# Order of work ahead of the scores in a masked-attention kernel: bias-row sums, rounding of q, lower parts of key block 1

**Profiler page.** The page is one execution under the profiler, slowest core; times in us unless marked ns, Lnnn a source line. Parts: engine busy times, 40 slices in busy tenths (PEclk is TensorE's granted clock), DMA queues, the critical chain, the costliest instruction groups (busy, mean ns, idle before and its releaser), DMA issues.

```text
span 254.4 us, 2562 instructions; the slowest of 8 cores (231.7 to 254.4 us)
## 1 busy us (share of the span) xinstructions
PE 246.7 (97%) x1004; PEld 205.4 (81%) x1004; DVE 194.4 (76%) x212; ACT 116.7 (46%) x131; POOL 14.1 (6%) x15
## 2 busy tenths in 40 slices
PE   8999799999999999999999999999999999999991
PEld 8788588888888888888888888888888888888881
DVE  3589978684399877777787999977788999844764
ACT  3276676441375644443320865444444555530321
POOL 0002300000000000000000002200000000005022
PEclk9999998888888888888888888888888999999998
DMA  7999970008999859393500765061424000000013
GB/s 160 297 320 312 321 246 6 1 3 214 295 286 362 172 172 211 116 201 121 165 0 0 154 184 159 1 164 32 136 48 119 0 0 3 0 0 0 3 43 122
DMA packets 10429, 32.74 MB, mean 129 GB/s; under 512 B 817, under 2 KB 1201, under 8 KB 8370
## 3 DMA queue, kind: packets, MB, share of 16 engines
q1 hardware_dynamic: 10274, 32.45, 45.5%
q10 hardware_dynamic: 144, 0.13, 0.2%
HBM read 31.53 MB, written 1.05 MB: 128 GB/s over the span
## 4 chain that ended last, share of the span: by engine, by line
PE 91%; DVE 4%; POOL 2%; ACT 1%; issue 1%; POOLq 0%; DVEq 0%; ACTq 0%
PE bank L256 28%; PE bank L257 28%; PE bank L258 28%; PE bank L269 2%; POOL r_rows L499 2%; PE bank L277 1%; PE bank L281 1%; PE bank L285 1%; DVE q_l L550 1%; DVE q_bk L567 1%; DVE wk_l L521 0%; PE bank L266 0%; ACT bank L398 0%; DVE y L727 0%; DVE q_bk L563 0%
## 5 line engine op out<-in xcount | busy, mean ns | idle before, releaser
L256 PE MATMUL bank<-qp_h,hi 128*128 128x512 f32 x128 | 55.2, 431 | 1.6 <-DVE qp_l L574 1.6
L258 PE MATMUL bank<-qp_h,lo 128*128 128x512 f32 x128 | 55.1, 431 | 0.0
L257 PE MATMUL bank<-qp_l,hi 128*128 128x512 f32 x128 | 55.1, 431 | 0.0
L256 PE MATMUL bank<-p_h,hi 128*128 128x512 f32 x128 | 52.6, 411 | 0.0
L258 PE MATMUL bank<-p_h,lo 128*128 128x512 f32 x128 | 52.6, 411 | 0.0
L257 PE MATMUL bank<-p_l,hi 128*128 128x512 f32 x128 | 52.6, 411 | 0.0
L521 DVE TENSOR_TENSOR lo<-raw,hi 128x1024 fp32r<-128x1024 f32 x34 | 43.2, 1276 | 0.1
L444 ACT ACTIVATE mag<-t_s 128x1024 f32<-128x1024 f32 (+1 forms) x17 | 17.2, 1012 | 47.0 <-DVE t_s L585 47.0
L385 ACT ACTIVATE hi<-raw 128x1024 fp32r<-128x1024 f32 x34 | 35.3, 1046 | 6.9 <-DMA raw<-keyT_in 6.9
L585 DVE TENSOR_TENSOR t_s<-bank,adj_s 128x1024 f32<-128x1024 f32 (+1 forms) x17 | 19.7, 1159 | 23.5 <-PE bank L258 16.3
L460 ACT ACTIVATE p_h<-t_s 128x1024 fp32r<-128x1024 f32 (+1 forms) x17 | 17.2, 1009 | 40.2 <-PE bank L258 40.2
(11 more groups left out here) (94 smaller groups left out, 244.7 us busy)
## 6 DMA issues: line engine op xcount, KB each, us to landing
raw<-keyT_in SPq DMA_DIRECT2D x8, 1024.0 KB, 10.5
adj_s<-adj_in SPq DMA_DIRECT2D x8, 1024.0 KB, 9.3
raw<-value_in SPq DMA_DIRECT2D x8, 1024.0 KB, 7.2
xw_s<-xw_in SPq DMA_DIRECT2D x3, 512.0 KB, 8.5
wk_s<-Wk_in SPq DMA_DIRECT2D x4, 256.0 KB, 9.8
raw<-WmT_in SPq DMA_DIRECT2D x1, 1024.0 KB, 17.8
raw<-Wv_in SPq DMA_DIRECT2D x1, 1024.0 KB, 10.1
y<-x_in SPq DMA_DIRECT2D x1, 1024.0 KB, 8.3
```

What stands on the lines that cost most here:

```text
L256: pe.matmul(dst, ah, bh, start=start, stop=False, skip_group_check=True)
L257: pe.matmul(dst, ah, bl, start=False, stop=False, skip_group_check=True)
L258: return pe.matmul(dst, al, bh, start=False, stop=stop, skip_group_check=True)
```

**Old kernel.**

| what | value |
|---|---|
| time, median of 2 runs | 256.41 us (256.15 to 256.67) |
| profiled execution, its own time | 256.21 us |
| its span, slowest core (core 1) | 254.4 us |
| spans of cores 0, 1, 4, 5 | 254.2, 254.4, 253.5, 254.1 us at a mean granted clock of 0.877 to 0.879 |
| spans of cores 2, 3, 6, 7 | 234.7, 232.1, 231.7, 232.6 us at 0.988 to 1.000 |
| TensorE matmul busy | 246.7 us, 97% of the span |
| VectorE, ScalarE, GpSimd busy | 194.4 us, 116.7 us, 14.1 us |
| chain that ended last | TensorE 91%, VectorE 4%, GpSimd 2%, ScalarE 1%, issue 1% |

**Task.**

```python
def reference(x, adj, key, value, Wq, bq, Wk, bk, Wv, bv, Wm, bm):
    # N = 4096, D = 512, all float32
    q = x @ Wq.T + bq
    k = key @ Wk.T + bk
    v = value @ Wv.T + bv
    scores = jnp.einsum('nd,md->nm', q, k) / N ** 0.5
    s = scores * adj                                    # adj is 0 or 1
    s = jnp.where(jnp.abs(s) < 1e-05, -1000000000.0, s)
    prob = jax.nn.softmax(s, axis=-1)
    a = jnp.einsum('nm,md->nd', prob, v) @ Wm.T + bm
    return _layernorm(x + a, axis=-1)                   # eps 1e-5, no gain or shift
```

**Change tried.** Three moves, with the same instructions on the same data. VectorE makes the four sums of `q_bk` after the lower parts of q chunks 0 and 1, ahead of the lower parts of Wk and q chunks 2 and 3; since the sums now run ahead of those lower parts, each waits for the high part of its own chunk of q. ScalarE rounds the four chunks of q in a row, and rounds Wk chunks 2 and 3 behind them. On VectorE both halves of the lower parts of key block 1 follow those of qp, where the first half came ahead of them.

```diff
             round_wk(0)
             round_wk(1)
             act.wait_ge(bias_in, 16)
-            round_q(0)
+            for o in range(C):
+                round_q(o)
             round_wk(2)
-            round_q(1)
             round_wk(3)
-            round_q(2)
-            round_q(3)
...
+            def add_to_bias_row(o):
+                if o == 0:
+                    dve.wait_ge(bias_op, 3)
+                    dve.tensor_scalar(q_bk[:, 0], bank[:, 4], bk_scaled[:, 0:1], bq_bk_sum[:, 0:1], ALU.mult,
+                                      ALU.add).then_inc(q_bk_done, 1)
+                else:
+                    dve.wait_ge(q_hi, o + 1)
+                    dve.wait_ge(q_bk_done, o)
+                    dve.scalar_tensor_tensor(q_bk[:, o], bank[:, 4 + o], bk_scaled[:, o:o + 1], q_bk[:, o - 1],
+                                             ALU.mult, ALU.add).then_inc(q_bk_done, 1)
+
             lower_wk(0)
             lower_wk(1)
             lower_q(0)
+            lower_q(1)
+            for o in range(C):
+                add_to_bias_row(o)
             lower_wk(2)
-            lower_q(1)
+            lower_q(2)
             lower_wk(3)
-            lower_q(2)
             lower_q(3)
-
-            dve.wait_ge(bias_op, 3)
-            dve.tensor_scalar(q_bk[:, 0], bank[:, 4], bk_scaled[:, 0:1], bq_bk_sum[:, 0:1], ALU.mult,
-                              ALU.add).then_inc(q_bk_done, 1)
-            for o in range(1, C):
-                dve.wait_ge(q_bk_done, o)
-                dve.scalar_tensor_tensor(q_bk[:, o], bank[:, 4 + o], bk_scaled[:, o:o + 1], q_bk[:, o - 1], ALU.mult,
-                                         ALU.add).then_inc(q_bk_done, 1)
             split_pieces(0, 0)
             split_pieces(0, 1)
-            split_pieces(1, 0)
             for d in range(C):
                 dve.wait_ge(qp_hi, d + 1)
                 dve.scalar_tensor_tensor(qp_l[:, d], bank[:, d], SCALE, qp_h[:, d].bitcast(F32), ALU.mult,
                                          ALU.subtract).then_inc(qp_lo, 1)
+            split_pieces(1, 0)
             split_pieces(1, 1)
```

**Estimate beforehand.** TensorE bounds the kernel, busy for 97% of the span; closing most of its 1.59 us hole gains 1.2 to 1.4 us. Expected 1.2 us less, 255.2 us, with unchanged work at the low clock; range 254.3 to 256.6 us.

**Effect.** New time over old: 0.9101, so faster.

| | kernel before | kernel after |
|---|---|---|
| first measurement, median | 256.47 us (10 executions, 256.15 to 256.87) | 233.11 us (11 executions, 232.94 to 266.41) |
| ratio, 95% interval | | 0.9101, 0.9069 to 0.9134 |
| on a later chip, in turn, median | 234.47 us (10 executions) | 232.90 us (6 executions) |
| ratio there, 95% interval | | 0.9936, 0.9922 to 0.995 |

The account below looks back on a forecast made before the run.

Parts of the forecast that it names:

- the base: Whole kernel: work at the low clock of 0.81 stays unchanged, so 1.2 us less gives 255.2 us.
- a longer low stretch: TensorE's clock falls sooner or recovers later by some 10 us, costing 1.9 us at 0.81 and giving 257.1 us.
- the hole: TensorE ahead of the first score product: idle time shrinks from 1.59 us to 0.2 to 0.4, gaining 1.2 to 1.4.
- The smaller gain: If VectorE is blocked until GpSimd ends, TensorE pauses 0.3 us inside qp and the gain is 0.8 us.
- The delay of VectorE: VectorE while GpSimd works: 2.05 us moves from a key block 0 subtraction to Wk chunk 3's lower part, just in time.
- GpSimd's sum: Bias row's sum over partitions: starts 2.5 us earlier, near 21.1, and ends near 25.2, so ScalarE seeds before qp chunk 0.

**Why the prediction was wrong.**

The change is worth 1.5 us and the clock is worth the rest. The prediction said 255.2 us, 1.2 us less than the 256.41 us of the kernel before; the measured time was 233.11 us, 23.4 us less than the 256.47 us measured with it. The main cause of the measured difference is that in the first measurement the kernel before ran with four of its eight cores at a low clock, and the kernel after did not. Cores 0, 1, 4 and 5 of the kernel before were granted 0.81 from about 35 to about 193 us, and made 154 products in the 40 us from 60 to 100 us, where cores 2, 3, 6 and 7 made 178 in the same execution. 158 us x (1 - 154/178) is 21 us, and the spans were 254 us against 232 us. Timed in turn on a later chip the kernel before took 234.47 us and the kernel after 232.90 us, a ratio of 0.9936 (0.9922 to 0.995).

**The step that failed: the base.** The prediction took 256.41 us, and the clock of 0.81 in the profile of the slowest core, as belonging to the kernel, and let only the order of work act on it. The table of spans already showed four cores of the same program at 232 to 235 us and a clock of 0.99 to 1.00. A range that held only what the order can do, 254.3 to 256.6 us, left out the case in which those four cores get the clock of the other four. The prediction did see the clock as a danger, but only in one direction, as a longer low stretch. It also priced it too high: at 0.81 a stretch of 10 us costs 10 x (1 - 154/178), 1.3 us and not 1.9 us, as the products are 13.5% fewer and not 19%.

**What the runs say of the order as the cause of the clock.** The kernel before leaves TensorE idle for 1.59 us ahead of its first score product, here called the hole. With the hole filled with seven extra products the kernel before took 234.8 us, on a chip (9) where it took 234.6 us unchanged. With a hole of 1.5 to 2.3 us put back, by letting the first score product wait for all four lower parts of qp, the kernel after took 1.0041 times the kernel before there, and 1.005 on another chip (6). On chip 9, executions with cores well below full clock were 4 of 31 of the kernel before, 1 of 10 with the hole filled and 2 of 10 with the hole put back; on chip 6 they were 5 of 23 of the kernel before, 2 of 10 of the kernel after, and none of 10 with the hole put back. So neither the presence of the hole nor its absence decided the clock there. Four of those 5 and both of those 2 show one pair of cores at 0.877 and a time near 254 us. A pair at that level is what the first profile of the kernel before shows, once on each die; it is a state that both kernels have, though two such pairs at once came in no later execution.

**What stays open.** In the first measurement all ten times of the kernel before were near 256.5 us, and ten of eleven of the kernel after between 232.9 and 235.1 us; the eleventh took 266.41 us, with cores 0 to 3 at 0.82 to 0.85. No experiment brought that contrast back, on three chips. Whether the order of the kernel before matters more to the clock under the conditions of that measurement, or those conditions changed between the runs of the two kernels, was not settled.

**The level of the low clock.** In the first profile of the kernel before it is 0.81, on two cores of each die, while the other two kept 1.00. The Trainium skill, in "TensorE: Matmul & The Clock Gate", section "Seeing it yourself", tells of a peak-current limiter that takes a whole die to 13/16 of the clock once a third core of it runs dense matmuls, and holds it there while the load lasts. The level agrees with this trace. The rest does not: here only half of a die went down, the low stretch ended at 193 us with TensorE still busy, and in most executions on two of the three chips eight busy cores kept full clock. The measurement decides.

**The hole: right, and closed a little better than forecast.** The prediction had scores start 0.2 to 0.4 us after the qp products (those of Wk-transposed times q), a gain of 1.2 to 1.4 us. In the trace of the slowest core 0.05 us were lost there and 0.12 us inside the qp products, against 1.75 us between the same two starts before; from the first qp product to the first score product it took 11.16 us, where the kernel before took 12.65. The measured times give 1.57 us (234.47 - 232.90), and the undisturbed cores of the two first traces agree (231.7 to 232.6 us for three of the four before, 229.9 to 231.6 us after). The smaller gain that it named for a pause of 0.3 us inside qp, 0.8 us, does not follow from its sum: 1.2 - 0.3 is 0.9.

**The delay of VectorE: right in place on seven of eight cores, and in size on the slowest.** While GpSimd summed the bias row over the partitions, one subtraction of VectorE was stretched by 2.05 us. The prediction moved this onto the lower part of Wk chunk 3. On core 4 it took 2.67 us there instead of 0.68, 1.99 us more, and TensorE lost 0.12 us at chunk 3; on six other cores it took 2.07 to 2.41 us, and on core 1 it took 0.68 us, and the delay fell on the subtractions of key block 0 behind it. The lower part of q chunk 2, which reads PSUM, took its usual 0.74 us, also on core 6, where it lies wholly inside GpSimd's row. The Trainium skill, "GPSIMD Engine Reference", section "Key points", says that GpSimd shares its SBUF interfaces with VectorE and that instructions with two SBUF inputs contend. By that rule the trace agrees: the stretched ones are the subtractions of two SBUF tensors. Not every one of them is: in the kernel before, the subtraction that had begun 0.23 us ahead of GpSimd took its usual 1.2 us.

**GpSimd's sum: later and shorter than forecast, and the two misses nearly cancel.** The prediction had it start 2.5 us earlier, as soon as its input was ready, and take 4.11 us again. Counted from the first qp product of each core, it started 1.4 us earlier on core 4, as it began 1.06 us after its input was done, and it took 3.25 us; so it ended 2.25 us earlier, against 2.5 in the forecast. What held its start back is not known. The shortness mattered: at 4.11 us from the same start it would have ended at 27.10 us, and ScalarE, which needs 1.03 us for the seed and about 0.7 us for the high part of qp chunk 0, would have been done near 28.8 us, by an estimate from these rows, where VectorE was ready at 28.63 us. That the forecast of the end held is in this part luck.

**Both halves of the change are needed.** With only the first half of key block 1 moved behind the lower parts of qp, the hole stayed at 1.59 us and the time within 0.1% of the kernel before, as ScalarE's first seed waits for GpSimd's sum. With only the bias sums and the rounding of q moved, the hole was 0.93 us and the gain 0.6 us. Together they win 1.5 us, as the two chains to the first score product, through GpSimd and through VectorE, had nearly the same length: VectorE waited only 0.4 us for the first in the kernel before. The bias sums and the rounding of q were not tried apart.

**Where the gain does not show.** On a chip (11) where every execution had a mean clock of about 0.975 on one die and 0.95 on the other, the kernels took 240.93 us before and 240.89 us after, and the seven extra products cost 1.45 us. The trace with the extra products shows 0.81 during the qp products: TensorE ended them at 30.02 us on core 4, and the lower part of qp for which the first score product waits was ready at 29.86 us. The slower TensorE had left no hole. The forecast that a closed hole is worth its length holds where the qp products run at full clock.

**What to carry to other kernels.**

Before a time is taken as the base of a forecast, read the clock and the span of every core: where the same program takes 232 us on one core and 254 us on another, the difference is the clock, and a change of order will be drowned by it or given credit for it. A ratio of some per cent from a change that closes a hole of 1.6 us is to be measured again, in turn, on another chip. A hole is the difference of two chains, so ask what becomes of it when TensorE is the slower one: at 0.81 the hole of this kernel was gone. When work is moved out from under another engine's shared access, put the delay on what now stands there: here it fell on the forecast instruction on seven of eight cores, with 1.4 to 2.0 us.

**What was not expected of the hardware.**

- The low clock falls on a pair of cores, not only on a die: 0.877 mean on two cores, 0.993 and more on the other six, in single executions of either kernel.
- TensorE idle for 2.10 us ahead of the scores on one core and for 1.80 us on another was followed by a granted clock of 0.50 (1.2 GHz) at 32 to 34 us, while 2.31 us and 1.80 us on other cores of the same execution were not. The spans of the two were 234.0 and 233.9 us, those of the others 231.1 to 232.9 us.
- Where the clock was 0.81 during the qp products, filling the place of the hole with seven products cost 1.45 us, as the slower TensorE no longer had to wait there.
- GpSimd's sum over the partitions of the same 128x512 tile took 4.10 to 4.11 us on the eight cores before and 3.25 to 3.61 us after. It began 0.13 to 0.15 us behind its input before, and 0.14 to 1.37 us behind it after (up to 2.23 us with the hole put back).
